# The last head pair of a linear attention written out, and its sums of squares by transposes and reduces

**Trace summary.** How to read it: one execution, slowest core, us unless ns; L and a number is a source line. 1 busy time by engine, 2 the same in 40 slices (tenths; PEclk the granted TensorE clock), 3 DMA queues, 4 the chain that set the end, 5 groups by cost and what they waited for, 6 DMA issues and landing times. The chain is left out here.

```text
span 2879.8 us, 50144 instructions
## 1 busy us (share of the span) xinstructions
PE 2635.6 (92%) x17194; PEld 2117.9 (74%) x17194; DVE 1703.8 (59%) x3300; ACT 1417.6 (49%) x2614; POOL 788.4 (27%) x802
## 2 busy tenths in 40 slices
PE   7899999979979999789999999999999999995573
PEld 6444444458768888588898998989999998984452
DVE  6688888636678888555555445454554545448321
ACT  6477777756568887544333333333333333337310
POOL 3521212110052222212222222222222222223574
PEclk9799999989989999899999999999999999996665
DMA  8964646030064544312222222222222222224476
GB/s 250 212 107 64 88 62 89 4 101 3 4 220 182 190 183 179 122 38 45 74 52 60 52 60 49 52 57 52 60 52 59 52 50 59 52 52 161 109 170 127
DMA packets 413693, 263.14 MB, mean 91 GB/s; under 512 B 258064, under 2 KB 375728, under 8 KB 404720
## 3 DMA queue, kind: packets, MB, share of 16 engines
q1 hardware_dynamic: 405216, 245.69, 33.6%
q0 software_dynamic: 8256, 14.52, 3.0%
HBM read 183.93 MB, written 80.40 MB: 92 GB/s over the span
## 5 line engine op out<-in xcount | busy, mean ns | idle before, releaser
L1774 POOL TENSOR_TENSOR lin_o2sum<-lin_o2sum,lin_o 128x512 f32<-128x512 f32 x128 | 183.7, 1435 | 956.0 <-ACT lin_o L1838 956.0
L737 DVE TENSOR_REDUCE score_pm<-score_SM 128x1 f32<-128x512 f32 (+3 forms) x608 | 364.5, 656 | 80.5 <-PE score_SM L597 47.8
L691 ACT ACTIVATE score_PR<-score_SE 128x512 f32<-128x512 f32 (+1 forms) x640 | 309.8, 557 | 106.2 <-PE score_SE L625 102.6
L2094 DVE TENSOR_TENSOR C_acc<-lin_OUT,C_acc 128x512 f32<-128x512 f32 x240 | 165.4, 692 | 228.7 <-PE lin_OUT L1956 227.3
L1912 PE MATMUL lin_PJ<-C_XH,lin_WH 128*128 128x512 f32 x774 | 254.8, 410 | 3.2 <-DVE C_XL L2121 3.2
L1815 ACT ACTIVATE lin_qT<-lin_PJ 128x512 f32<-128x512 f32 x129 | 77.0, 597 | 357.5 <-PE lin_PJ L1912 357.5
L597 PE MATMUL score_SM<-A_KR,A_QR 96*128 96x512 bf16 (+3 forms) x768 | 229.8, 341 | 12.4 <-DVEq L81 9.6
L1912 PE MATMUL lin_PJ<-C_XL,lin_WH 128*128 128x512 f32 x774 | 240.6, 392 | 0.0
L1912 PE MATMUL lin_PJ<-C_XH,lin_WL 128*128 128x512 f32 x774 | 239.9, 391 | 0.0
L2128 DVE STREAM_TRANSPOSE lin_kblk<-lin_kT 128x512 f32<-128x512 f32 x113 | 80.4, 712 | 224.1 <-ACT lin_kT L1819 223.8
L625 PE MATMUL score_SE<-A_QR,A_KR 99*128 99x512 bf16 (+3 forms) x768 | 210.5, 330 | 2.0 <-ACT score_PR L691 1.5
(11 more groups left out here) (361 smaller groups left out, 6507.1 us busy)
## 6 DMA issues: line engine op xcount, KB each, us to landing
experts_sq<-B_roots SPq DMA_DIRECT2D x64, 1024.0 KB, 4.6
k_turned<-lin_kblk SPq DMA_DIRECT2D x113, 256.0 KB, 2.0
lin_krow<-k_turned SPq DMA_DIRECT2D x452, 64.0 KB, 2.3
A_QR<-q_parts SPq DMA_DIRECT2D x96, 128.0 KB, 6.2
A_KR<-k_parts SPq DMA_DIRECT2D x96, 128.0 KB, 6.8
kept_GU<-L_ffn_gate_up_proj SPq DMA_DIRECT2D x48, 192.0 KB, 3.0
v_rows<-inp_vt SPq DMA_DIRECT2D x32, 256.0 KB, 4.1
A_V<-v_rows SPq DMA_DIRECT2D x16, 512.0 KB, 10.7
```

Of the source, the lines that this page charges most:

```text
L691: nc.scalar.activation(PR[:, st % BUFS, h, 0:width], SE[:, e % RING, 0:width], ACT.Exp, scale=SCALE)\
L737: nc.vector.tensor_reduce(pm[:, n % 2, h0:h0 + nh, t, k0 // CHUNK], SM[:, count % RING, 0:nh * nk].rearrange("p (h k) -> p h k", h=nh), AX ...
L1774: nc.gpsimd.tensor_tensor(o2sum[:, c], o2sum[:, c], o2[:], ALU.add).then_inc(pool_sum, 1)
L2094: nc.vector.tensor_tensor(dst, OUT[:, half], dst, ALU.add).then_inc(dve_acc[half], 1)
```

**Old kernel.**

- median of 3 runs: 2879.99 us (2879.44 to 2882.33)
- the profiled execution: 2881.59 us, span 2879.8 us
- TensorE (PE) busy over the span: 2635.6 us, 92%
- VectorE (DVE), ScalarE (ACT), GpSimd (POOL) busy: 1703.8, 1417.6, 788.4 us
- mean granted TensorE clock: 0.947

**Task.**

```
def step(kv, blk):
    qi, ki, vi = blk
    inter = jnp.einsum('bhld,bhde->bhle', qi * q_decay, kv)
    qk = jnp.einsum('bhld,bhmd->bhlm', qi, ki) * diag_decay
    intra = jnp.einsum('bhlm,bhme->bhle', qk, vi)
    kv = block_decay * kv + jnp.einsum('bhld,bhle->bhde', ki * k_decay, vi)
    return (kv, inter + intra)
...
o = o.transpose(0, 2, 1, 3).reshape(b, n, H * D)
var = jnp.mean(jnp.square(o), axis=-1, keepdims=True)
o = o * jax.lax.rsqrt(var + EPS) * rms_weight
o = jax.nn.sigmoid(hidden_states @ w_gate) * o
return o @ w_out
```

**Patch.** The last pair is written out too, and leaves out all that served a next pair: the loads, the keys turned, the weights' high and low halves, the projections. The 32 products with a column of ones go. In their place, for each block c of tokens in the last pair, TensorE transposes the four 128x128 tiles of o2sum into the S bank, between the projections and the attention product of the first turn of the next block (for the last block, behind the last output product), and VectorE sums them over the free axis into rs.

```diff
@@ scalar @@
+                    elif last:
+                        gated_high(i)
+                        square(i)
+                        act.preload_act_table(ACT.Sqrt)
...
@@ tensor @@
+            def turn_sums(c, i):
+
+                pe.wait_ge(pool_sum, done((HP - 1) * TURNS + 2 * c + 1))
+                pe.wait_ge(dve_sd, done(i))
+                for b in range(B4):
+                    ins = nc.tensor.transpose(S[:, b, :], o2sum[:, c, b, :], ident[:])
+                ins.then_inc(pe_sum, 1)
...
+                    if last and c and j:
+                        pe.wait_ge(dve_rsum, c)
                     pe.wait_ge(act_k, done(i))
                     pe.wait_ge(dve_sd, done(i - 1))
...
                     else:
                         output(i - 1, g, 0)
                         pe.wait_ge(dve_kv, g * STATES + 2 * c)
+                    if last and c and j == 0:
+                        turn_sums(c - 1, i)
...
+                    elif last:
+                        output(i, g, j)
+                        turn_sums(c, i)
                     else:
 
                         project_qk(i + 1, 0, 0, g + 1)
...
-            head_pair(0, True)
-            with pe.Fori(1, HP) as g:
-                head_pair(g, False)
-
-            pe.wait_ge(memsets, 1)
-            pe.wait_ge(pool_sum, done(H * NBLK - 1))
-            pe.wait_ge(act_v, done(H * NBLK + 1))
-            VS = VP[:].rearrange("p b l -> p (b l)")
-            for b in range(B4):
-                for c in range(NBLK):
-                    t = b * NBLK + c
-                    ins = nc.tensor.matmul(VS[:, t:t + 1], o2sum[:, c, b, :], ones[:, 0:1], start=True, stop=True)
-            ins.then_inc(pe_sum, 1)
+            head_pair(0, first=True)
+            with pe.Fori(1, HP - 1) as g:
+                head_pair(g)
+            head_pair(HP - 1, last=True)
...
@@ vector @@
+            def token_sums(c):
+
+                dve.wait_ge(pe_sum, c + 1)
+                nc.vector.tensor_reduce(rs_v[:, :, c, :], S[:], AX.X, ALU.add).then_inc(dve_rsum, 1)
...
+                    if last and c and j == 0:
+                        token_sums(c - 1)
-                    if (c, j) == (LAST, 1):
+                    if (c, j) == (LAST, 1) and not last:
                         weights_low(g + 1, 0)
                         weights_low(g + 1, 1)
...
-            dve.wait_ge(pe_sum, 1)
-            nc.vector.tensor_scalar(rs[:], VP[:].rearrange("p b l -> p (b l)")[:, 0:TILES], 1.0 / HD, 1.0e-6,
-                                    ALU.mult, ALU.add).then_inc(mean_ready, 1)
+            head_pair(HP - 1, last=True)
+            token_sums(LAST)
+            dve.wait_ge(dve_rsum, NBLK)
+            nc.vector.tensor_scalar(rs[:], rs[:], 1.0 / HD, 1.0e-6, ALU.mult, ALU.add).then_inc(mean_ready, 1)
```

More of the change, by code:

```diff
@@ L1614, in linear_attention_phase @@
         dec = ph.sb("dec", [P, 2, 2, BLK])
-        ones = ph.sb("ones", [P, 2])
         o2sum = ph.sb("o2sum", [P, NBLK, B4, BLK])
@@ L1642, in linear_attention_phase @@
         VP = ph.ps("VP", [P, 2, 2 * DH])
-        (w_in, wo_in, wo_scaled, woh_ready, act_goh, dve_gol, rms_in, dec_loaded, x_in, dec_ready, wh_ready, wl_ready, wo_ready, memsets, sum_set,
+        (w_in, wo_in, wo_scaled, woh_ready, act_goh, dve_gol, rms_in, dec_loaded, x_in, dec_ready, wh_ready, wl_ready, wo_ready, dve_rsum, sum_set,
          pe_q, pe_k, pe_v, pe_g, pe_s, pe_o, pe_kv, pe_out0, pe_out1, pe_sum,
@@ L1646, in linear_attention_phase @@
          dve_sd, dve_kd, dve_kv, dve_go, dve_acc0, dve_acc1, mean_ready, root_ready) = ph.sems(
-            "w_in wo_in wo_scaled woh_ready act_goh dve_gol rms_in dec_loaded x_in dec_ready wh_ready wl_ready wo_ready memsets sum_set "
+            "w_in wo_in wo_scaled woh_ready act_goh dve_gol rms_in dec_loaded x_in dec_ready wh_ready wl_ready wo_ready dve_rsum sum_set "
             "pe_q pe_k pe_v pe_g pe_s pe_o pe_kv pe_out0 pe_out1 pe_sum "
@@ L1662, in linear_attention_phase @@
         x_v = X[:].rearrange("p (b c) n -> p b c n", b=B4)
+        rs_v = rs[:].rearrange("p (b c o) -> p b c o", b=B4, o=1)
         EARLY = 2
@@ L1720, in _, with head_pair @@
             key_rows(0, 0, 0)
-            def head_pair(g, following):
+            def head_pair(g, following=None):
                 for c, j in itertools.product(range(NBLK), range(2)):
@@ L1726, in head_pair @@
                     if (c, j) == (LAST, 1):
-                        key_rows(g + 1, 0, 0)
+                        if following is not None:
+                            key_rows(g + 1, 0, 0)
                     elif c1 < LAST:
                         key_rows(g, c1, j1)
-                    elif (c1, j1) == (LAST, 0):
+                    elif (c1, j1) == (LAST, 0) and following is not None:
                         sp.wait_ge(dec_ready, g + 1)
@@ L1744, in _ @@
                 head_pair(g, g + 1)
-            head_pair(HP - 1, 0)
+            head_pair(HP - 1)
             sp.wait_ge(later_in, 16 * len(later))
-            sp.wait_ge(w_in, 64 * (HP + 1))
-            sp.wait_ge(wo_in, 16 * (HP + 1))
-            sp.wait_ge(dec_loaded, 16 * (HP + 1))
+            sp.wait_ge(w_in, 64 * HP)
+            sp.wait_ge(wo_in, 16 * HP)
+            sp.wait_ge(dec_loaded, 16 * HP)
             sp.wait_ge(x_in, 16)
[L1751 to L1754, removed]
+            for j in range(2):
+                sp.wait_ge(k_out[j], 16 * (HP * LAST + 1))
+                sp.wait_ge(k_in[j], 16 * QUADS * (HP * LAST + 1))
         @block.gpsimd
@@ L1855, in _, with head_pair @@
             values(1, 0, 1)
-            def head_pair(g, first):
+            def head_pair(g, first=False, last=False):
                 for c, j in itertools.product(range(NBLK), range(2)):
@@ L1895, in head_pair @@
                         act.preload_act_table(ACT.Silu)
-            head_pair(0, True)
-            with act.Fori(1, HP) as g:
-                head_pair(g, False)
+            head_pair(0, first=True)
+            with act.Fori(1, HP - 1) as g:
+                head_pair(g)
+            head_pair(HP - 1, last=True)
             act.wait_ge(mean_ready, 1)
@@ L2041, in head_pair @@
                         project_v(i + 2, 0, 1, g + 1)
-            head_pair(0, True)
-            with pe.Fori(1, HP) as g:
-                head_pair(g, False)
-            pe.wait_ge(memsets, 1)
-            pe.wait_ge(pool_sum, done(H * NBLK - 1))
-            pe.wait_ge(act_v, done(H * NBLK + 1))
-            VS = VP[:].rearrange("p b l -> p (b l)")
-            for b in range(B4):
-                for c in range(NBLK):
-                    t = b * NBLK + c
-                    ins = nc.tensor.matmul(VS[:, t:t + 1], o2sum[:, c, b, :], ones[:, 0:1], start=True, stop=True)
-            ins.then_inc(pe_sum, 1)
+            head_pair(0, first=True)
+            with pe.Fori(1, HP - 1) as g:
+                head_pair(g)
+            head_pair(HP - 1, last=True)
         @block.vector
         def _(dve):
-            nc.vector.memset(ones[:], 1.0).then_inc(memsets, 1)
             dve.wait_ge(rms_in, 16)
@@ L2139, in _, with head_pair @@
             weights_out(0, (slice(0, 1), slice(1, 2)))
-            dve.wait_ge(memsets, 1)
-            def head_pair(g, first):
+            def token_sums(c):
+                dve.wait_ge(pe_sum, c + 1)
+                nc.vector.tensor_reduce(rs_v[:, :, c, :], S[:], AX.X, ALU.add).then_inc(dve_rsum, 1)
+            def head_pair(g, first=False, last=False):
                 for c, j in itertools.product(range(NBLK), range(2)):
@@ L2205, in head_pair @@
                             variances(1)
-                    if (c, j) == (LAST, 1):
+                    if (c, j) == (LAST, 1) and not last:
                         weights_out(g + 1, [bass.ds((h + 1 + k) % H, 1) for k in range(2)])
-            head_pair(0, True)
-            with dve.Fori(1, HP) as g:
-                head_pair(g, False)
-            dve.wait_ge(pe_sum, 1)
-            nc.vector.tensor_scalar(rs[:], VP[:].rearrange("p b l -> p (b l)")[:, 0:TILES], 1.0 / HD, 1.0e-6,
-                                    ALU.mult, ALU.add).then_inc(mean_ready, 1)
+            head_pair(0, first=True)
+            with dve.Fori(1, HP - 1) as g:
+                head_pair(g)
+            head_pair(HP - 1, last=True)
+            token_sums(LAST)
+            dve.wait_ge(dve_rsum, NBLK)
+            nc.vector.tensor_scalar(rs[:], rs[:], 1.0 / HD, 1.0e-6, ALU.mult, ALU.add).then_inc(mean_ready, 1)
             dve.wait_ge(root_ready, 1)
```

**Predicted.** The prediction took TensorE to bound the kernel in the head pairs, with a tail behind the last attention product computing only the token sums. 2880.0 - 15 (tail) + 4 (transposes) - 0.5 (clock) = 2868.5 us, range 2864.0 to 2873.5 us.

**Effect.** About level: a run takes 0.3% less time than it did.

The changed kernel took 2872.42 us (median of 9 runs, 2870.15 to 2876.20), the kernel before 2882.07 us (9 runs, 2878.66 to 2884.03): a ratio of 0.997 (95% interval 0.996 to 0.998), 9.65 us less by the medians. The profiled executions have spans of 2879.8 and 2872.9 us.

What follows compares the result with a forecast made beforehand.

Steps and rivals of the forecast that it cites:

- the starting point: Time of the kernel before the change, from which the forecast subtracts and adds its terms: 2880.0 us.
- The tail: Behind the last head's attention product, to the last reciprocal: about 6.5 us instead of 21.4, so 15 us gone.
- The steps and their order: New tail: gate 0.69 us, high half 0.63, low half 0.68, output product, transposes, reduce, then scale, root and reciprocal.
- The term that was mis-sized: TensorE in the new tail: output product 1.5 us and four transposes 0.6, estimated from spacings of an earlier stretch.
- Seven sets of four transposes in the last pair: Inside a pair that TensorE bounds: 0.45 to 0.64 us a set, about 4 us added.
- The fear that each set costs 2 us more: Last pair: TensorE waits 1.3 us for GpSimd's add, next gate 0.7 later; 14 us more, 2882.5 us; slower given 0.02.
- Written-out code costs nothing: Last pair: writing it out was expected to cost nothing, as nothing was visible in the first pair.
- Half a microsecond from a higher clock in the next phase: Next stage, after the tail: it may start at a higher granted clock than before, 0.5 us less.

**Why the prediction was right, and where it was not.**

Forecast was 2868.5 us, 11.5 us less, with a range of 2864.0 to 2873.5 us; the measured median is 2872.42 us, 9.65 us less, in the upper part of the range. Of the 3.9 us between forecast and median, 2.1 us are the starting point: I took 2880.0 us from three runs, and nine runs gave 2882.07 us.

**The main cause.** Before the change, 21.4 us passed between the last attention product that anybody reads and the last reciprocal, after which the next phase may start: 9.2 us until the token sums began, mostly projections for a pair that doesn't exist, 11.35 us of one-column products, 0.9 us for the root. After the change it is 7.33 us. These 14.1 us are the gain; the eight head pairs ahead of it became 5.1 us longer. That both halves of the change are needed was shown apart: leaving out the dead work alone brought the kernel to 2877.66 us, changing the sums alone to 2875.77 us, of some 2882 us.

**The tail: 15 us forecast, 14.1 measured.** The steps and their order were right: gate, high and low half of the gated output, output product, four transposes, reduce, root. The term that was mis-sized is TensorE's: I took 1.5 us for the output product and 0.6 us for the transposes, from spacings at a granted clock of 1.00. TensorE stood idle for 2.6 us before them, the granted clock fell from 1.00 to 0.50 during the output product, and they took 2.1 and 1.06 us. With that gap filled by transposes whose result nobody reads, the clock stayed at 1.00 and the tail was 6.42 us, where I had reckoned 6.5.

**Seven sets of four transposes in the last pair, which TensorE fills: about 4 us forecast, 3.1 measured.** With all tiles in the same places the last pair took 154.71 us with them and 151.64 us without: 0.44 us a set, just under the 0.45 to 0.64 us forecast. GpSimd's add and VectorE's reduces delayed nothing that the trace shows: with the sets and without them TensorE has one wait in that pair, 0.3 us for qd. The fear that each set costs 2 us more did not come true.

**Written-out code costs nothing: true, and it gains.** I expected zero. The start of the last pair shows it. Before, the loop goes back there:

```profile
2397.46 0.46 PE L2008 MATMUL lin_O<-lin_sd,lin_v 128*128 128x128 f32 x2 [0.48 <-POOL lin_qd L1769]
...
2408.61 1.15 PE L1989 MATMUL lin_S<-lin_qT,lin_kT 128*128 128x128 f32 x8 [0.72 <-issue]
...
2412.89 1.13 PE L2008 MATMUL lin_O<-lin_sd,lin_v 128*128 128x128 f32 x8 [0.37 <-POOL lin_qd L1769]
```

and after, the code runs straight on:

```profile
2402.26 0.46 PE L2025 MATMUL lin_O<-lin_sd,lin_v 128*128 128x128 f32 x2 [0.37 <-POOL lin_qd L1769]
...
2412.54 1.05 PE L2004 MATMUL lin_S<-lin_qT,lin_kT 128*128 128x128 f32 x8
...
2416.20 1.05 PE L2025 MATMUL lin_O<-lin_sd,lin_v 128*128 128x128 f32 x8
```

At the start of the last pair there is then no wait for issue and none for GpSimd. From the last attention product of one pair to the first of the next it is 15.43 us before and 13.94 us after. The other goings back took 15.25 to 15.98 us in the kernel before; entering the loop from straight code took 13.93 us. In the run that left out the dead work alone, the pairs were 2.1 us shorter in all; 1.5 us of it lie at this place, and for the other 0.6 us no run shows a cause.

**Half a microsecond from a higher clock in the next phase: not there.** Its first 19 us ran at a granted clock of 0.50, and so they did before the change.

**What the forecast did not have at all: 4.2 us for the place of the tiles.** The column of ones was a tile of its own, and with it gone the phase's later tiles moved by 32 bytes in each partition of the on-chip memory. Each ordinary turn of the loop then took 10.58 us in place of 10.53 us, over the 96 turns of the loop, and the last pair's 16 turns grew alike. With the unused tile put back, and nothing else, the pairs were 4.2 us shorter and the kernel took 2868.07 us in place of 2872.42 us. My count of what the change adds was a count of instructions, and this came with none.

The terms add up. For the pairs: 4.2 us by the place of the tiles (1368.86 less 1364.65), 2.9 us by the sums in the last pair (1364.65 less 1361.73), and 2.1 us off in the run with the last pair written out and nothing added to it (1363.80 less 1361.73): 5.1 us more. With 14.1 us off in the tail the phase is 9.0 us shorter, against 9.65 us between the medians. So the forecast came near by errors that partly cancelled: 1.1 us too much for the sets and 2.1 us left out on one side, 0.9 us of tail, 0.5 us of clock and 4.2 us of layout on the other. That the median fell into the range is in part luck: the largest of these terms was not in the forecast.

**What to carry to other kernels.**

Look behind the last product that somebody reads: a loop that works ahead does so in its last round as well, and its tail is bare time. Take what is left there in small pieces into the last round where another engine has room; changing the way of the sums alone gave 5.9 us and leaving out the dead work alone 4.0 us, where both together, with the tiles in their old places, gave 13.6 us. After any edit that adds or drops a tile, compare the length of unchanged turns in the two traces: if it moved, put the old addresses back before judging the edit.

**What the runs showed of the hardware.**

- The place of tiles in SBUF moved TensorE's speed. Four kernels with o2sum and the tiles behind it starting 32 bytes further, against those of XL and the weights, had ordinary turns of the loop of 10.533 us; three without had 10.580 us, and one with only the tiles from qd on moved 10.567 us. The products that got longer (389 to 395 ns in the median) read operands whose own addresses had not changed. By the Trainium skill, SBUF — State Buffer, section Who interferes with whom, "PE and ACT never wait on anyone". By that rule a move of other tiles would leave TensorE's products as they are; the measurement is at odds with it, by 0.047 us in a turn of 10.5 us. Which access meets TensorE's, and how, stays open: the larger share, 0.034 us, goes with o2sum, qT, kT, v and gT, and with all of the phase's tiles at multiples of 64 bytes the turn stayed at 10.580 us.
- One-column products go by the clock as well: 64 of them took 11.35 us when the clock fell during them (0.61 in the mean) and 13.65 us when it had fallen before (0.50).
- Taking dead work away in front of TensorE's last work lowered the clock for that work: with the projections gone, TensorE was idle for 2.6 us and the one-column products ran at a granted clock of 0.50 in place of 0.61. The work was dead, but it had kept the clock up.
